# Expert shares sent with the token rows and applied in the expert stage; halves added on GpSimd, transposes one pair ahead

### Which function is being tuned?

```python
abel_out = gelu(xn @ abel_w + abel_b)
topw, topi = top_k(xn @ moe_gate_w + moe_gate_b, 2)
topw = softmax(topw)                       # the two shares of a token, they add up to 1
h = gelu(einsum('bsd,edh->ebsh', xn, ew1) + eb1)
eo = einsum('ebsh,ehd->ebsd', h, ew2) + eb2
moe_out = sum over the two chosen experts of share * eo
for i in range(3):
    moe_out = moe_out @ expm(gens[i])
gate = sigmoid(concat([abel_out, moe_out]) @ gc_w + gc_b)
out = residual + abel_out * (1 - gate) + moe_out * gate
```

### What was edited?

Each token's first share, 1 / (1 + exp(gap)), is worked out in the attention stage (`shares` on ScalarE, a reciprocal in `find_slots`) and stored in column D+3 of the row that is scattered. In the expert stage `where_back` turns it into the share of this tile's expert, ScalarE scales the expert's `eb2` by it (`bias`), and `down_out` multiplies by the share and adds that. In the last stage the two halves are therefore only added, on GpSimd, and `weighted` and `mix` are gone. TensorE turns pair j+1 before it multiplies pair j. The extra gate column of `R` and the last two tiles of `abel_out` are worked out before the end of the expert stage. The buffers `wt1` and `wt2` go, `share`, `odds`, `lean` and `eb2w` come.

```diff
@@ expert shares: computed in the attention stage, beside the routing @@
+            def shares(c, p):
+
+                act.wait_ge(s_gap_ready, c + 2)
+                act.activation(odds[:, p, :], gap[:, p, :], ACT.Exp).then_inc(s_odds, 1)
+                act.wait_ge(s_odds, 2 * c + 3)
+                act.activation(odds[:, p, :], odds[:, p, :], ACT.Identity, bias=1.0).then_inc(s_odds, 1)
...
+                if k == 0 and at > 1:
+                    shares(j - 3, 1 - par)
                 if k == 0 and not last:
                     x_out(a)
...
             flipped(3, 2)
+            shares(PAIRS - 2, 0)
             flipped(4, 0)
             flipped(5, 1)
-            act.wait_ge(s_gap_ready, PAIRS)
-            act.activation(wt2[:], gap[:], ACT.Exp).then_inc(s_gates, 1)
+            shares(PAIRS - 1, 1)
... find_slots, on VectorE
+                dve.wait_ge(s_odds, 2 * c + 4)
+                dve.reciprocal(xrow[p][:, :, D + 3], odds[:, p, :])
                 step(dve.tensor_tensor(picked[:], onehot[:], ranked.unsqueeze(1).to_broadcast([128, 2, 3, E]), ALU.mult))
@@ expert stage: ScalarE @@
+            def bias(t, p):
+
+                e = act.value_load(exi[0:1, bass.ds(t, 1)], min_val=0, max_val=E - 1)
+                act.wait_ge(s_back_to, t + 1)
+                after(act, s_eo_ready, t - 1)
+                act.activation(eb2w[p][:], eb2[:, bass.ds(e, 1), :].rearrange("p a n -> p (a n)"), ACT.Copy,
+                               scale=share[:, bass.ds(t, 1)]).then_inc(s_eb2w, 1)
+
...
                     t = 2 * i + (2 + p)
+                    bias(t, p)
                     tokT_out(t + 2, p)
                     gelu(t + 1, 1 - p)
...
             t = SLOT_TILES - 2
-            gelu(t + 1, 1)
+            bias(t, 0)
             act.activation(pre_all[:, SLOT_TILES // 2 - 2:TILES, 0:D], pre_all[:, SLOT_TILES // 2 - 2:TILES, 0:D],
                            ACT.Gelu).then_inc(s_abel_done, 1)
+            gelu(t + 1, 1)
+            bias(t + 1, 1)
@@ expert stage: VectorE @@
                 dve.wait_ge((s_tok_ld0, s_tok_ld1)[p], ldcount)
+                dve.tensor_scalar(lean[p][:], tok[p][:, D + 3:D + 4], -2.0, 1.0, ALU.mult, ALU.add)
...
+                dve.scalar_tensor_tensor(out=share[:, bass.ds(t, 1)], in0=second[p][:], scalar=lean[p][:, 0:1],
+                                         in1=tok[p][:, D + 3:D + 4], op0=ALU.mult, op1=ALU.add)
...
             def down_out(t, p, stored):
-                e = dve.value_load(exi[0:1, bass.ds(t, 1)], min_val=0, max_val=E - 1)
+                dve.wait_ge(s_eb2w, t + 1)
                 dve.wait_ge(s_down_mm, t + 1)
                 after(dve, (s_back0, s_back1)[p], stored)
-                dve.tensor_tensor(eo[p], ps[:, 4 + p, 0:D], eb2[:, bass.ds(e, 1), :].rearrange("p a n -> p (a n)"),
-                                  ALU.add).then_inc(s_eo_ready, 1)
+                dve.scalar_tensor_tensor(out=eo[p], in0=ps[:, 4 + p, 0:D], scalar=share[:, bass.ds(t, 1)], in1=eb2w[p][:],
+                                         op0=ALU.mult, op1=ALU.add).then_inc(s_eo_ready, 1)
@@ last stage: GpSimd @@
+            for j in range(PAIRS):
+                p = j % 2
+                pool.wait_ge(s_pair_ld[j], 32)
+                if j > 1:
+                    pool.wait_ge(s_m_tr, j - 1)
+                pool.tensor_tensor(moe[p][:, 0:2, :], G[:, 3 * j:3 * j + 2, 0:D], G[:, 3 * j:3 * j + 2, D:2 * D], ALU.add)
+                pool.tensor_tensor(moe[p][0:PROWS, 2, :], G[0:PROWS, 3 * j + 2, 0:D], G[0:PROWS, 3 * j + 2, D:2 * D],
+                                   ALU.add).then_inc(s_mix, 1)
@@ last stage: TensorE @@
-            def rotate(j, p, peeled):
-
-                mb = 2 + 3 * p
+            def turn_moe(j, p):
+
                 pe.wait_ge(s_mix, j + 1)
-                if not peeled:
+                if j:
                     pe.wait_ge(s_mT_cp, j)
... the six transposes, as before
                 last.then_inc(s_m_tr, 1)
+
+            def rotate(j, p):
+
+                mb = 2 + 3 * p
                 pe.wait_ge(s_mT_cp, j + 1)
... the twelve matmuls, as before
             pe.wait_ge(s_r_wide, 1)
+            turn_moe(0, 0)
             for j in range(PAIRS):
-                rotate(j, j % 2, j == 0)
+                if j < PAIRS - 1:
+                    turn_moe(j + 1, (j + 1) % 2)
+                rotate(j, j % 2)
@@ last stage: ScalarE loses weighted, VectorE loses mix @@
-            weighted(0, 0)
-            weighted(1, 1)
             turned(0, 0)
-            for j in range(PAIRS - 2):
+            for j in range(PAIRS - 1):
                 turned(j + 1, (j + 1) % 2)
                 gate(j, j % 2)
-                weighted(j + 2, j % 2)
...
-            mix(0, 0)
             for j in range(PAIRS):
                 p = j % 2
-                if j < PAIRS - 1:
-                    mix(j + 1, 1 - p)
```

More of the change, by code:

```diff
@@ L104, in early_fusion_program @@
         R = sb("R", [128, 2, RG])
-        AW = 33760
+        AW = 30736
         arena = sb("arena", [128, AW])
@@ L236, in early_fusion_program @@
         rowid = sb("rowid", [128, TILES])
-        gap, wt1, wt2, zab, zmo = (sb(n, [128, TILES]) for n in ("gap", "wt1", "wt2", "zab", "zmo"))
+        zab, zmo = (sb(n, [128, TILES]) for n in ("zab", "zmo"))
+        gap = sb("gap", [128, 2, 3])
+        odds = sb("odds", [128, 2, 3])
+        lean = [sb(f"lean{k}", [128, 1]) for k in range(2)]
+        share = sb("share", [128, SLOT_TILES])
+        eb2w = [sb(f"eb2w{k}", [128, D]) for k in range(2)]
         cnti = sb("cnti", [128, E], I32)
@@ L346, in early_fusion_program @@
         s_gap_ready = sem("gap_ready")
-        s_gates = sem("gates")
+        s_odds = sem("odds")
+        s_eb2w = sem("eb2w")
         s_sent0 = sem("sent0")
@@ L369, in early_fusion_program @@
         s_r_wide = sem("r_wide")
-        s_weights_ready = sem("weights_ready")
-        s_weighted = sem("weighted")
         s_mix = sem("mix")
@@ L1124, in rotate @@
                 last.then_inc(s_m_tr, 1)
+            def rotate(j, p):
+                mb = 2 + 3 * p
                 pe.wait_ge(s_mT_cp, j + 1)
-                if isinstance(j, int):
-                    after(pe, s_mr_ev, j - 1)
-                else:
+                if j > 1:
                     pe.wait_ge(s_mr_ev, j - 1)
@@ L1293, in _ @@
             pp_out(q + 1, 1)
+            shares(PAIRS - 3, 1)
             for b in range(2):
@@ L1348, in _ @@
             gelu(0, 0)
+            act.wait_ge(s_ld_eb2, 16)
+            bias(0, 0)
             tokT_out(2, 0)
             gelu(1, 1)
+            bias(1, 1)
             tokT_out(3, 1)
@@ L1373, in gate @@
                 act.activation(zg[:, 3 * p:3 * p + 3], zg[:, 3 * p:3 * p + 3], ACT.Exp, scale=-1.0).then_inc(s_z_exp, 1)
[L1375 to L1385, removed]
-            weighted(0, 0)
-            weighted(1, 1)
             turned(0, 0)
-            for j in range(PAIRS - 2):
+            for j in range(PAIRS - 1):
                 turned(j + 1, (j + 1) % 2)
                 gate(j, j % 2)
-                weighted(j + 2, j % 2)
-            turned(PAIRS - 1, 1)
-            gate(PAIRS - 2, 0)
             gate(PAIRS - 1, 1)
@@ L1527, in pick_experts @@
                 step(last)
-                dve.tensor_tensor(gap[:, bass.ds(3 * c, 3)], best[:, :, 1], best[:, :, 0],
-                                  ALU.subtract).then_inc(s_gap_ready, 1)
+                dve.tensor_tensor(gap[:, p, :], best[:, :, 1], best[:, :, 0], ALU.subtract).then_inc(s_gap_ready, 1)
                 for u in range(3):
@@ L1693, in _ @@
             dve.memset(counts[:], 0.0)
+            dve.memset(gap[:], 0.0).then_inc(s_gap_ready, 1)
             step(dve.tensor_scalar(less[:], em8[:], float(E), ident[:, 0:1], ALU.add, ALU.mult))
@@ L1803, in _ @@
             where_back(2, 0, 32)
-            dve.wait_ge(s_ld_eb2, 16)
             down_out(0, 0, 0)
@@ L1807, in _ @@
             dve.tensor_copy(R[:, :, 0:D], ps[:, 7, :].rearrange("p (k n) -> p k n", k=2)).then_inc(s_fin_ready, 1)
+            for k in range(2):
+                step(dve.tensor_tensor_reduce(ysum[:, 0, :], ps[:, 7, k * D:(k + 1) * D], gcw[:, D:2 * D], 1.0, 0.0,
+                                              ALU.mult, ALU.add, zmo[:, k:k + 1]))
+            dve.tensor_copy(R[:, :, D], zmo[:, 0:2]).then_inc(s_r_wide, 1)
             where_back(3, 1, 32)
@@ L1820, in _ @@
             step.loop(moebase + 2 * (SLOT_TILES // 2 - 2))
+            dve.wait_ge(s_abel_done, 1)
+            abel_out(SLOT_TILES // 2 - 2, TILES - (SLOT_TILES // 2 - 2))
+            step(dve.tensor_scalar(zab[:], zab[:], gcb[:, 0:1], None, ALU.add))
+            dve.memset(zg[:], 0.0)
             t = SLOT_TILES - 2
@@ L1823, in _ @@
             down_out(t + 1, 1, 16 * (t // 2))
[L1826 to L1834, removed]
             def gate(j, p):
```

### What does the profiler show before the change?

One profiled execution on the slowest core, in us unless ns is written; L12 is line 12 of the kernel. 1 busy time (PEld: TensorE's weight loads), 2 busy tenths in 40 slices (PEclk: granted clock), 3 DMA queues, 4 the chain that ended last, 5 costly groups with the idle time before them and its releaser, 6 DMA issues.

```text
span 642.3 us, 15179 instructions
## 1 busy us (share of the span) xinstructions
PE 564.5 (88%) x4905; PEld 455.1 (71%) x4906; DVE 383.3 (60%) x1029; ACT 280.6 (44%) x682; POOL 187.2 (29%) x193
## 2 busy tenths in 40 slices
PE   4697999898989898998978999999999999994784
PEld 2464676666666675767757788889999999994453
DVE  7647767686877869695893763323333333333486
ACT  1134666464554646563541122444444444442341
POOL 7300223223436363331257370122232222222000
PEclk9797999999999999999996999999999999998698
DMA  8849999400001010100001063467677676673812
GB/s 271 257 141 328 348 349 348 152 1 19 30 0 44 0 44 1 46 3 17 30 1 46 1 249 88 135 206 208 217 212 213 204 219 219 202 215 121 281 64 85
DMA packets 65783, 90.16 MB, mean 140 GB/s; under 512 B 5937, under 2 KB 46865, under 8 KB 65617
## 3 DMA queue, kind: packets, MB, share of 16 engines
q1 hardware_dynamic: 60368, 75.54, 38.6%
q0 software_dynamic: 5376, 14.11, 6.2%
HBM read 51.40 MB, written 38.22 MB: 140 GB/s over the span
## 4 chain that ended last, share of the span: by engine, by line
PE 32%; issue 27%; DVE 19%; ACT 9%; POOL 8%; DMA 3%; SPq 1%; DVEq 0%; POOLq 0%; ACTq 0%
PE ps L639 11%; POOL eod L629 7%; ACT arena L1146 6%; PE ps L804 5%; DMA arena<-in_patches 2%; PE ps L759 2%; PE ps L752 2%; PE ps L745 2%; ACT arena L1182 1%; DVE arena L1857 1%; PE ps L685 1%; DVE arena L1831 1%; DVE ysum L1479 1%; DVE arena L1467 1%; DVE mx L1465 1%
## 5 line engine op out<-in xcount | busy, mean ns | idle before, releaser
L1146 ACT ACTIVATE arena<-ps 128x512 f32<-128x512 f32 (+4 forms) x312 | 138.2, 496 | 211.1 <-PE ps L722 46.2
L1071 PE MATMUL ps<-arena 128*128 128x128 f32 x768 | 93.7, 275 | 0.7 <-ACT arena L1146 0.7
L629 POOL DMA_INDIRECT eod<-arena,backi x48 | 46.6, 970 | 156.1 <-DVE arena L1787 156.1
L1080 PE MATMUL ps<-arena 128*128 x384 | 91.0, 379 | 0.0
L1071 PEld LDWEIGHTS ps<-arena 128*128 128x128 f32 x768 | 89.6, 192 | 1.0 <-ACT arena L1146 1.0
L639 PE MATMUL ps<-arena 128*72 128x256 f32 (+5 forms) x264 | 74.0, 432 | 13.4 <-DMA arena<-in_patches 13.4
L1340 ACT ACTIVATE arena<-ps,eb1T 128x128 f32<-128x128 f32 x192 | 54.9, 368 | 70.2 <-PE ps L1071 70.2
L1787 DVE TENSOR_TENSOR arena<-ps,arena 128x256 f32<-128x256 f32 x48 | 20.4, 424 | 100.7 <-PE ps L1080 100.7
L1080 PEld LDWEIGHTS ps<-arena 128*128 128x128 f32 x384 | 69.1, 190 | 8.0
L639 PEld LDWEIGHTS ps<-arena 128*128 128x128 f32 (+1 forms) x264 | 45.8, 183 | 34.0 <-DMA arena<-in_patches 13.6
L571 POOL DMA_INDIRECT xg<-xrow,slots x48 | 47.1, 981 | 73.8 <-DVE slots L1550 61.2
(11 more groups left out here) (198 smaller groups left out, 874.8 us busy)
## 6 DMA issues: line engine op xcount, KB each, us to landing
arena<-in_ew SPq DMA_DIRECT2D x56, 512.0 KB, 3.7
xg<-blank SPq DMA_DIRECT2D x21, 1088.0 KB, 13.0
arena<-xg SPq DMA_DIRECT2D x48, 136.0 KB, 3.0
arena<-eod SPq DMA_DIRECT2D x8, 512.0 KB
out<-arena SPq DMA_DIRECT2D x16, 128.0 KB
arena<-in_patches SPq DMA_DIRECT2D x1, 1296.0 KB
arena<-eod SPq DMA_DIRECT2D x8, 144.0 KB
arena<-in_eb SPq DMA_DIRECT2D x1, 1024.0 KB, 10.4
```

Of the source, the lines that this page charges most:

```text
L629: pool.indirect_dma_start(out=eod, out_offset=bass.IndirectOffsetOnAxis(ap=backi[:, t:t + 1], axis=0), in_=eo[t % 2], in_offset=None).then ...
L1071: last = pe.matmul(ps[:, 1 + p, m * 128:(m + 1) * 128], w1[p][:, k, m * 128:(m + 1) * 128], tokT[p][:, k, :], start=(k == 0), stop=(k == 1))
L1080: last = pe.matmul(ps[:, 4 + p, 0:D], hidT[p][:, k, :], w, start=(k == 0), stop=(k == 3))
L1146: return act.activation(o, i_, ACT.Copy)
```

### How fast was the old version?

| | |
|---|---|
| median of 3 runs | 643.82 us (641.94 to 644.60) |
| profiled execution: its own time | 644.16 us |
| profiled execution: its span | 642.3 us |
| TensorE busy (matmul) | 564.5 us, 88% |
| VectorE / ScalarE / GpSimd busy | 383.3 / 280.6 / 187.2 us |
| expert stage, about | 401 to 589 us of the span |
| last stage, about | 589 to 642 us of the span |

### What was predicted before the run?

The prediction took a ring of transposes, ScalarE's copy and matmuls, 4.60 us a pair, to bound the last stage. It summed 643.8 - 5.5 + 1.0 + 0.5 = 639.8 us and predicted 639.5 us, 8 times in 10 between 636.8 and 642.4.

### Faster or slower?

The edit saved 1.0% of the run time.

Beside the kernel before on the same chip the changed kernel took 636.49 us (median of 4 runs, 636.23 to 636.73) against 643.13 us (4 runs, 641.94 to 644.60): a ratio of 0.9896, 95% interval 0.9872 to 0.9919, or 6.6 us less.

A forecast was written before the change was run, and what follows sets the result against it.

The forecast's parts named there:

- Each pair gains 0.9 us, six periods, 5.5 us in all: Last stage: hiding ScalarE's copy under the previous pair's matmuls saves 0.9 us a pair, over six periods 5.5 us.
- TensorE's cycle: Last stage: with transposes one pair ahead, TensorE needs 0.80 us of transposes plus 2.89 us of matmuls, 3.69 us a pair.
- TensorE to set the pace: Last stage: VectorE without the mix needs some 2.6 us and some waiting, GpSimd's adds about 1725 ns, both under TensorE's 3.69 us.
- the first pair as a small gain: Last stage: the first pair gains little, because the second pair's transposes now come before its matmuls; six periods are counted.
- The expert stage should not move: Expert stage: TensorE is busy all 160 us, ScalarE 71.87 us, so a scaled copy of about 0.4 us per tile fits.
- The gate column, worked out early, may cost half a microsecond: Start of the expert stage: the gate column, moved there, may cost 0.5 us while its pipeline fills.
- Two ScalarE steps and a reciprocal for each pair: Attention stage, eight pairs: ScalarE's steps should hide; the reciprocal on VectorE's path costs 0.1 to 0.2 us each, 1 us in all.
- the base of the sum: Whole kernel: the time of the kernel before, taken as 643.8 us, from which the forecast's gains and costs were counted.
- The forecast's sum: Whole kernel: 643.8 - 5.5 + 1.0 + 0.5 = 639.8 us, with the likeliest case put at 639.5 us.

### Why the forecast had the side right and the time wrong

**The main cause.** The kernel became faster because its last stage lost a wait from each pair. TensorE used to transpose a pair, wait 0.8 us for ScalarE's copy, and multiply: a period of 4.60 us. Turning the next pair first hides the copy, and adding the halves on GpSimd takes the 1.2 us of `mix` (the scaling and adding of the halves) off VectorE, which would have been the next limit. The last stage went from 53.0 and 52.5 us in two traces of the kernel before to 47.5 and 45.9 us in two of the changed kernel, 6.0 us less in the mean; some 0.4 us of that is the clock, by the first pair's matmuls (5.44 and 4.49 us before, 4.26 and 4.93 us after). With TensorE's order put back, the rest of the change left alone, the last stage took 50.4 us at a period of 4.25 us; with the turning ahead alone, on the kernel before, 48.9 us at 4.1 us. Each part pays alone, and both together are needed for the whole.

**Each pair gains 0.9 us, six periods, 5.5 us in all.** The size held: 5.55 us between the first traces of the two kernels, 6.5 us between the second ones. The reasoning behind it missed in several places whose errors partly cancelled, so that the size held in part by luck. The forecast took TensorE's cycle to be 0.80 + 2.89 = 3.69 us. It is 3.18 us, start to start, since each group of operations begins before the recorded end of the one ahead of it when nothing waits. And it took TensorE to set the pace. It does so in the first pairs; then VectorE waits for the store of the pair two before, as only two result buffers exist: 4.3 us in four places in one trace of the changed kernel, where the pairs' gates stand again 3.68 us apart on average, and 3.2 us in the other, where they stand 3.44 us apart. With four result buffers the pairs followed every 3.18 us and the last stage took 44.7 us. The forecast looked at engines alone; the store's ring, nearly slack at 4.60 us a pair (one wait of 1.0 us in two traces of the kernel before), was the next limit and went unseen.

It also counted the first pair as a small gain and the end as nothing. From the start of the first pair's matmuls to the end of the last pair's the changed kernel needs 28.2 and 27.3 us in its two traces, the kernel before 37.3 and 36.7 us: 9.1 and 9.4 us less. But its first matmuls start 4.6 and 4.5 us after the first transposes instead of 2.1 and 2.5 us, since the second pair's halves must be loaded, added and turned before them. And from the end of the last matmuls to the end of the span it needs 8.2 us in both traces instead of 6.5 us; with four result buffers these were 6.5 us again, so this too is the stores.

**The expert stage should not move.** It did not: 226.3 us from the eighth pair's transposes of the attention stage to the first load of the halves, in the first traces of both kernels, with a scaled copy of 0.515 us per tile added to ScalarE (0.4 us was estimated) and TensorE busy for 160 us of 160.

**The gate column, worked out early, may cost half a microsecond.** It cost next to nothing: it lies in that same stretch, which took 226.30 and 225.96 us before, 226.32 and 226.29 us after, so at most 0.4 us.

**Two ScalarE steps and a reciprocal for each pair, of which the reciprocal alone costs, 1 us in all.** Close: 1.2 us between the first and the sixth pair of the attention stage (181.67 against 180.39 us), gone when they were left out (180.43 us). The reciprocal took 0.18 us a time and in seven of nine places followed a wait for TensorE; it waited for ScalarE's steps in one place only (4.3 us, between the sixth and the eighth pair, a stretch that took 68.47 us with them and 68.60 us without), so these were hidden, as forecast.

**The step that failed is the base of the sum.** The sum began at 643.8 us, the median of three runs, as if the kernel before took that time and the change would be subtracted from it. In later runs the same kernel took 641.16 and 641.21 us (two sets, 27 runs, 639.5 to 644.7). Its times fall into two groups, 639.5 to 642.4 and 643.6 to 644.7 us: two of the first four runs lie in the upper one, and six of the later 27. The trace from which the forecast was made is of an execution of 644.16 us and carried 2.0 us that belonged to that execution: TensorE's clock was at half (1.2 GHz) from 337 to 347 us, on a stretch where TensorE set the pace, whereas in a second trace of the same program it was back at full (2.4 GHz) by 344 us, and twelve matmuls of that stretch took 2.87 us instead of 4.64 us. In sum, 641.2 - 6.0 + 1.2 = 636.4 us, which is what the changed kernel took (636.49 and 636.43 us in two sets); that it agrees so closely is partly luck, as the last stage alone differed by 1.5 us between the changed kernel's two traces. The forecast's sum, 639.8 us, is 3.4 us above that: 2.6 us are the base, 0.5 us the cost that did not arise, 0.5 us the last stage's somewhat larger gain, less 0.2 us for the shares. The range ended at 636.8 us, as it allowed for doubt in the terms and none for the base. So of the 6.6 us first measured, 4.8 us are what the change moves when measured beside 11 runs of the kernel before (ratio 0.9926, 0.9907 to 0.9945); that the remainder is the scatter of the kernel before is shown for the 2 us of the traced execution, and only argued for the runs of the median, which have no trace.

The Trainium skill, "TensorE: Matmul & The Clock Gate", Part 1, says of the clock's rise at a kernel's start that its point varies from run to run of one kernel. The two traces of the kernel before show the same of a fall and of the rise behind it: after the same pause at 320 us the clock was down at 322 to 326 us in one and not before 337 us in the other, and after the pause at 336 us it was back by 343 us in one and at 347 us in the other.

### What carries over to other kernels?

When a stage is a ring of several engines, work out each ring that passes through it, the stores and their buffers among them: after the first is cut, the next may be a wait that the old period hid entirely. Measure the scatter of the kernel before, and look whether its trace carries a cost of that run alone (a clock that fell on a critical stretch), before subtracting anything from its time. Where a change has two parts in one stage, measure each alone: here the parts gave 2.6 and 4.1 us, both together 5.6 us because the stores then set a limit, and 8.3 us with that limit lifted.

### What did the runs show of the hardware that was not expected?

GpSimd's adds slow VectorE down. The three operations of `finish` (the last step on the result, VectorE), each with two inputs in SBUF, take 1.27 us when GpSimd is idle, as always in the last stage of the kernel before, 1.48 to 1.49 us when part of an add runs beside them, and 2.29 us in the worst case, when they run (612.76 to 615.05 us of the changed kernel's first trace) beside two adds of GpSimd, of which the timeline is:

```profile
613.41 1.36 POOL L642 TENSOR_TENSOR arena<-arena 128x512 f32<-128x512 f32 x1 [1.72 <-PE ps L1134]
614.73 0.91 POOL L643 TENSOR_TENSOR arena<-arena 72x256 f32<-72x256 f32 x1
```

GpSimd itself pays less (1.36 us instead of 1.27 us, 0.91 us instead of 0.72 us). The Trainium skill, "GPSIMD Engine Reference", section 1, "Specifications", says that the two engines share their SBUF interfaces and contend when VectorE has two SBUF inputs; this trace agrees. What it cost the changed kernel is not shown by itself: the 2.29 us fell where `finish` had slid behind a store. With four result buffers the same operations took up to 1.49 us and TensorE's pairs still followed every 3.18 us; VectorE then kept the same pace without idle time (gates at 609.18, 612.37 and 615.54 us), so it has little slack left.
